# First value tile by fp32 matmuls, output groups turned by DMA, and earlier hand-over work

**Profiler page.** One profiled execution on the slowest core, in us unless ns is written; L12 is line 12 of the kernel. 1 busy time (PEld: TensorE's weight loads), 2 busy tenths in 40 slices (PEclk: granted clock), 3 DMA queues, 4 the chain that ended last, 5 costly groups with the idle time before them and its releaser, 6 DMA issues.

```text
span 1326.7 us, 29140 instructions
## 1 busy us (share of the span) xinstructions
PE 1278.7 (96%) x10944; PEld 706.7 (53%) x10944; DVE 997.7 (75%) x2270; ACT 782.9 (59%) x1327; POOL 800.4 (60%) x552
## 2 busy tenths in 40 slices
PE   3999999999998999999999999999999999999998
PEld 1454444444443445666666666666666666666543
DVE  7897488875565777888888888888888888888221
ACT  4646111112222147888888888888888888887600
POOL 0000124223333228898999899899899999989700
PEclk9999999999999999999999999999999999999999
DMA  7555956524555446567744333343463352331141
GB/s 291 207 173 124 241 172 208 174 79 148 193 158 168 134 106 76 74 95 117 105 138 129 101 102 97 121 143 98 138 207 91 120 167 91 97 90 54 63 147 54
DMA packets 149130, 175.44 MB, mean 132 GB/s; under 512 B 46080, under 2 KB 103424, under 8 KB 148992
## 3 DMA queue, kind: packets, MB, share of 16 engines
q1 hardware_dynamic: 132128, 157.33, 43.2%
q10 hardware_dynamic: 16864, 16.26, 3.8%
HBM read 113.38 MB, written 59.90 MB: 131 GB/s over the span
## 4 chain that ended last, share of the span: by engine, by line
PE 62%; DVE 19%; ACT 8%; issue 5%; ACTq 3%; DMA 1%; SPq 1%; POOL 0%; POOLq 0%; DVEq 0%
PE bank L223 8%; PE bank L224 8%; PE bank L225 8%; PE bank L1431 8%; PE bank L706 7%; PE bank L1459 5%; PE bank L1460 5%; PE bank L1081 4%; PE bank L1082 4%; PE bank L1083 4%; DVE arena L937 3%; ACTq L757 3%; DVE arena L726 2%; ACT arena L1286 2%; DVE arena L1355 1%
## 5 line engine op out<-in xcount | busy, mean ns | idle before, releaser
L1212 POOL TENSOR_TENSOR arena<-arena 128x768 f16<-128x768 f32 x384 | 621.5, 1648 | 83.8 <-DVE arena L1355 72.9
L1286 ACT ACTIVATE arena<-bank 128x512 f32<-128x512 f32 x448 | 263.3, 588 | 78.9 <-PE bank L1431 78.5
L723 DVE CUSTOM_DVE_ANT_0 bank<-bank,arena 128x128 f32<-128x128 f32 (+3 forms) x512 | 242.8, 500 | 85.6 <-PE bank L706 85.4
L1293 ACT ACTIVATE arena<-arena 128x768 f16<-128x768 f32 (+1 forms) x320 | 248.4, 776 | 6.1
L223 PE MATMUL bank<-wslot,xnT_h 128*128 128x512 f16 x640 | 243.0, 380 | 2.1 <-ACT xnT_l L1270 1.2
L225 PE MATMUL bank<-wslot,xnT_l 128*128 128x512 f16 x640 | 242.0, 378 | 0.0
L224 PE MATMUL bank<-wslot,xnT_h 128*128 128x512 f16 x640 | 241.8, 378 | 0.0
L1431 PE MATMUL bank<-arena 98*128 98x128 f16 (+3 forms) x1152 | 221.3, 273 | 5.7 <-DMA arena<-arena 3.4
L706 PE MATMUL bank<-arena 96*128 96x512 f16 (+3 forms) x768 | 220.8, 327 | 1.5 <-DVE arena L726 0.3
L888 POOL TENSOR_TENSOR arena<-arena 128x512 f32<-128x512 f32 x32 | 52.4, 1637 | 248.3 <-DVE arena L960 248.2
L1081 PE MATMUL bank<-xnT_h,arena 128*128 128x512 f16 x512 | 194.8, 380 | 6.1 <-DVE arena L1058 3.7
(11 more groups left out here) (114 smaller groups left out, 1711.0 us busy)
## 6 DMA issues: line engine op xcount, KB each, us to landing
arena<-v_scr SPq DMA_DIRECT2D x64, 130.0 KB, 2.6
arena<-in_L_attn_x SPq DMA_DIRECT2D x16, 512.0 KB, 8.0
q_scr<-arena ACTq DMA_DIRECT2D x64, 128.0 KB
w_scr<-arena SPq DMA_DIRECT2D x32, 256.0 KB, 2.2
arena<-q_scr SPq DMA_DIRECT2D x64, 128.0 KB, 2.5
arena<-k_scr SPq DMA_DIRECT2D x64, 128.0 KB, 2.5
wslot<-w_scr SPq DMA_DIRECT2D x16, 512.0 KB, 4.3
arena<-in_L_attn_x SPq DMA_DIRECT2D x32, 256.0 KB, 3.2
```

Of the source, the lines that this page charges most:

```text
L1212: nc.gpsimd.tensor_tensor(p_l[:, n % 2, cs], p32[:, cs], p_h[:, n % 2, cs], ALU.subtract).then_inc(s_lop, 1)
L1286: act.activation(p32[:, 512 * u:512 * u + 512], src, ACT.Exp, scale=scale).then_inc(s_exp, 1)
L1293: act.activation(p_h[:, n % 2, at:end], p32[:, at:end], ACT.Copy).then_inc(s_hi, 1)
```

**Starting point.**

| what | value |
|---|---|
| time, median of 3 runs | 1330.09 us (1328.39 to 1330.99) |
| profiled execution: its own time, its span | 1328.53 us, 1326.7 us |
| TensorE matmuls busy | 1278.7 us, 96% |
| VectorE busy | 997.7 us, 75% |
| GpSimd busy | 800.4 us, 60% |
| ScalarE busy | 782.9 us, 59% |
| chain that ended last, by engine | PE 62%, DVE 19%, ACT 8%, issue 5% |

**Reference program.**

```python
xn = _layernorm(x, axis=-1)                       # x: (2, 1024, 1024) fp32
q = (xn @ wq).reshape(b, s, H, HD)                # H = 32, HD = 32
k = (xn @ wk).reshape(b, s, H, HD)
v = (xn @ wv).reshape(b, s, H, HD)
q, k = _apply_rotary(q, cos, sin), _apply_rotary(k, cos, sin)
scores = jnp.einsum('bqhd,bkhd->bhqk', q, k) * scale
scores = jnp.where(causal[None, None], scores, jnp.finfo(scores.dtype).min)
probs = jax.nn.softmax(scores, axis=-1)
attn = jnp.einsum('bhqk,bkhd->bqhd', probs, v).reshape(b, s, d) @ wo
w = _dequantize(W_q, scale, zero)                 # int4 in groups of 64
out = x + attn + jnp.einsum('bsi,oi->bso', xn, w)
```

**Change tried.** In the first stage V of tile 0 is computed from the fp32 tile: TensorE transposes it in fp32, ScalarE copies it, and 16 fp32 matmuls multiply it with the unsplit wv. V of tile t then stands one pair of transpositions earlier in TensorE's order, and the last two transpositions stand between the halves of V of tile 7. In the second stage an unpacking step is cut in two halves at different chunks, the copy of the fp32 identity moves from chunk 25 to chunk 15, an Exp on one column stands at chunk 2, and the writes of chunk 30 go from ScalarE's queue to SyncE's. In the third stage groups 0 to 13 are no longer transposed by TensorE: groups 0 to 9 are written to DRAM unturned and turned by a transposing DMA when they are loaded back, groups 10 to 13 are turned by a transposing DMA from SBUF. Groups 14 and 15 stay as they were.

```diff
+BY_PE = 14
...
-    o_scr = nc.dram_tensor("o_scr", (10, P, 2, S), F16, kind="Internal").ap()
+    o_scr = nc.dram_tensor("o_scr", (10, 2, P, S), F16, kind="Internal").ap()
...
                         b = p // FIRST_T
-                        wait(pe, s_oTl[b], (64, 32)[b])
-                if p >= FIRST_T and c >= 2:
-
-                    wait(pe, s_oth, 9 + c)
-                    wait(pe, s_otl, 9 + c)
+                        wait(pe, s_oTl[b], (256, 64)[b])
+                if p >= FIRST_T and 2 <= c < BY_PE - 8:
+                    for r in range(2):
+                        wait(pe, s_om[r], 16 * (9 + c))
+                elif p >= FIRST_T and c >= 2:
+                    wait(pe, s_oth, 9 + c - BY_PE)
+                    wait(pe, s_otl, 9 + c - BY_PE)
...
                 if n < 4:
                     wait(sp, s_wl, 2 * n + 2)
+                    if n < 3:
+                        wait(sp, s_vfirst, 2 * n + 2)
+                    else:
+                        wait(sp, s_v, 2)
...
+            def first_copy(k):
+                act.wait_ge(s_first, k + 1)
+                act.activation(xn32[:, 4 * k:4 * k + 4, :], banks[6 + k][:].rearrange("p (c s) -> p c s", s=P),
+                               ACT.Copy).then_inc(s_firstc, 1)
...
             deviation(0)
             normal(0)
+            first_copy(0)
+            first_copy(1)
             normal(1)
             act.wait_ge(s_wup, 1)
+            wv_high(0)
+            wv_high(1)
             transposed(0)
-            wv_high(0)
             transposed(1)
-            for c in range(1, 6):
+            deviation(1)
+            for c in range(2, IC):
                 wv_high(c)
-            deviation(1)
-            for c in range(6, IC):
-                wv_high(c)
+            v_high(0)
             normal(2)
             normal(3)
...
-                v_high(k - 1)
-            v_high(7)
+                v_high(k)
...
-            nc.vector.tensor_copy(tmp[:, 0:1], w_up[:, 2:3]).then_inc(s_wup, 1)
+            nc.vector.tensor_scalar(v_first_scale[:], w_up[:, 2:3], V_SCALE, None, ALU.mult).then_inc(s_wup, 1)
+            variance(1)
+            wv_low(0)
             transposed(0)
-            wv_low(0)
             transposed(1)
-            for c in range(1, 4):
+            wv_low(1)
+            wv_low(2)
+            inverse(1)
+            for c in range(3, IC):
                 wv_low(c)
-            variance(1)
-            for c in range(4, 6):
-                wv_low(c)
-            inverse(1)
-            for c in range(6, IC):
-                wv_low(c)
+            v_low(0)
             x_low(2)
             x_low(3)
...
-                v_low(k - 1)
+                v_low(k)
...
+            def first_transposes(k):
+                src = xt[:, 0].rearrange("p (m q a) -> p a m q", q=P, a=2)
+                for m in range(4):
+                    ins = pe.transpose(banks[6 + k][:, m * P:(m + 1) * P], src[:, k, m, :], ident_first)
+                ins.then_inc(s_first, 1)
+            def first_chunk(c):
+                wait(pe, s_firstc, c // 4 + 1)
+                wait(pe, s_wv[c // 2], 16)
+                for n in range(2):
+                    ins = pe.matmul(banks[4 + n][:], xn32[:, c, :], w_raw[:, c, 512 * n:512 * n + 512],
+                                    start=(c == 0), stop=(c == IC - 1))
+                    if c == IC - 1:
+                        ins.then_inc(s_v, 1)
+                if c < IC - 1:
+                    ins.then_inc(s_vfirst, 1)
...
+            pe.wait_ge(s_id, 4)
+            pe.wait_ge(s_xn, 1)
+            first_transposes(0)
+            first_transposes(1)
+            for c in range(4):
+                first_chunk(c)
             transposes(0)
             transposes(1)
-            pe.wait_ge(s_th, 1)
-            pe.wait_ge(s_tl, 1)
+            for c in range(4, IC):
+                first_chunk(c)
+            pe.wait_ge(s_th, 2)
+            pe.wait_ge(s_tl, 2)
             for c in range(IC):
                 pe.wait_ge(s_wh, c + 1)
                 pe.wait_ge(s_wl, c + 1)
                 for n in range(2):
-                    ins = v_chunk(0, n, c)
+                    ins = v_chunk(1, n, c)
                     if c == IC - 1:
                         ins.then_inc(s_v, 1)
-            for t in range(1, 8):
-                transposes(2 * t)
-                transposes(2 * t + 1)
+            for t in range(2, 8):
+                transposes(2 * t - 2)
+                transposes(2 * t - 1)
                 pe.wait_ge(s_th, t + 1)
                 pe.wait_ge(s_tl, t + 1)
                 for n in range(2):
                     wait(pe, s_vl0, 2 * (t - 2) + n + 1)
+                    if t == 7 and n == 1:
+                        transposes(14)
+                        transposes(15)
                     for c in range(IC):
                         ins = v_chunk(t, n, c)
                     ins.then_inc(s_v, 1)
...
-        UNPACK_AT = {2: 0, 5: 1, 8: 2, 11: 3}
+        UNPACK_AT = {2: (0, 0), 3: (0, 1), 5: (1, 0), 6: (1, 1), 8: (2, 0), 9: (2, 1), 10: (3, 0), 11: (3, 1)}
         WO_MAX_AT = {1: 0, 3: 1, 4: 2, 6: 3}
-        MAX_AT, SCALE_AT, FIRST_JOB, CONST_AT = 12, 13, 14, 25
+        MAX_AT, SCALE_AT, FIRST_JOB, IDENT_AT, CONST_AT = 12, 13, 14, 15, 25
...
-        def turned_group(n):
+        def moved_group(n):
             if n >= 7 and n % 4 == 3:
                 return (n - 7) // 4, 0
             if n >= 8 and n % 4 == 0:
                 return (n - 8) // 4, 1
             return None
+        def turned_group(n):
+            moved = moved_group(n)
+            return moved if moved is not None and moved[0] >= BY_PE else None
...
+                if n == 2:
+                    act.activation(sd[:, 0, 0:1], ve[:, 0, 0:1], ACT.Exp)
...
-                if n < NGRP * CH - 1:
+                if n < NGRP * CH - 2:
...
-                if n == CONST_AT:
+                if n == IDENT_AT:
                     nc.vector.tensor_copy(ident32, ident[:]).then_inc(s_i32, 1)
...
-            def load_oT(r, c0, n, t0):
-                g0 = c0 + 8 * (t0 // S)
-                sp.dma_start(xnT[r][:, c0:c0 + n, t0:t0 + S],
-                             o_scr[g0:g0 + n, :, r, :].rearrange("c p s -> p c s")).then_inc(s_oTl[t0 // S], 16)
-
-            def store_group(g):
-                wait(sp, s_oth, g + 1)
-                wait(sp, s_otl, g + 1)
-                sp.dma_start(o_scr[g], oT_s).then_inc(s_ow, 16)
+            def load_oT(r, g):
+                c, t0 = g % 8, S * (g // 8)
+                sp.dma_start_transpose(xnT[r][:, c, t0:t0 + S].rearrange("p (t s) -> p t s", s=P),
+                                       o_scr[g, r]).then_inc(s_oTl[g // 8], 16)
+            def move_group(g, r):
+                src = (o_h, o_l)[r]
+                wait(sp, (s_oh, s_ol)[r], g + 1)
+                if g < 10:
+                    sp.dma_start(o_scr[g, r], src).then_inc(s_om[r], 16)
+                else:
+                    wait(sp, s_f, FIRST_O)
+                    sp.dma_start_transpose(xnT[r][:, g - 8, S:2 * S].rearrange("p (t s) -> p t s", s=P),
+                                           src).then_inc(s_om[r], 16)
...
-            n = NGRP * CH - 1
-            wait(sp, s_rh, 2 * (n + 1))
-            wait(sp, s_rl, 2 * (n + 1))
-            for part, src in ((0, rh), (1, rl)):
-                for ab in range(2):
-                    chunk_out(sp, n, part, ab, src[:, n % 2, ab])
+            for n in (NGRP * CH - 2, NGRP * CH - 1):
+                wait(sp, s_rh, 2 * (n + 1))
+                wait(sp, s_rl, 2 * (n + 1))
+                for part, src in ((0, rh), (1, rl)):
+                    for ab in range(2):
+                        chunk_out(sp, n, part, ab, src[:, n % 2, ab])
...
                     wait(sp, s_f, 40)
-                    wait(sp, s_ow, 16 * 8)
-                    load_oT((n - 39) // 2, 4 * ((n - 39) % 2), 4, 0)
+                    for r in range(2):
+                        wait(sp, s_om[r], 16 * 8)
+                        for g in range(2 * (n - 39), 2 * (n - 39) + 2):
+                            load_oT(r, g)
                 if 48 <= n < 50:
                     wait(sp, s_f, 48)
-                    wait(sp, s_ow, 16 * 10)
-                    load_oT(n - 48, 0, 2, S)
+                    for r in range(2):
+                        wait(sp, s_om[r], 16 * 10)
+                        load_oT(r, n - 40)
                 if n + 1 < PAIRS:
                     max_rows(n + 1)
                 if n + AHEAD - 1 < FIRST_T:
                     store_piece(n + AHEAD - 1)
-                if n >= 9 and n % 4 == 1 and (n - 9) // 4 < 10:
-                    store_group((n - 9) // 4)
+                if moved_group(n) is not None and moved_group(n)[0] < BY_PE:
+                    move_group(*moved_group(n))
...
             def group_low(g):
                 wait(pool, s_oh, g + 1)
-                wait(pool, s_ot, 2 * g)
```

(103 more changed lines are left out.)

**After the run.** The edit saved 1.2% of the run time.

The changed kernel took 1314.13 us (1310.39 to 1316.62, 4 runs) beside 1330.54 us (1328.39 to 1332.21) of the kernel before: a ratio of 0.9875, with a 95% interval of 0.9851 to 0.9900. On a second chip, where the kernel before takes about 1326 us, it took 1313.71 us, a ratio of 0.9899 (0.9881 to 0.9917). The forecast was 1302 us within 1286 to 1318, so the direction and the range held, and the gain of 16.4 us is not much over half of the 28 us that were summed.

The account below looks back on a forecast made before the run. The bound differs by stage: TensorE in attention (398 of 400 us busy), VectorE's in-order stream in the first stage. Gains of 8 + 5 + 2 + 1 + 12 = 28 us gave 1302 us, range 1286 to 1318.

Parts of the forecast that it names:

- Attention, forecast 12 us: Attention stage: 28 blocks of eight transpositions, 0.63 us each, 17.6 us in all, leave TensorE; 12 us taken as gain.
- the reason for the discount: Attention: 12 us taken of 17.6 because the transposing DMAs share one queue with the loads that each pair needs.
- the sentence that GpSimd at 91% leaves room: Attention: GpSimd, busy 364 of 400 us, was said to leave room for the 17.6 us of transpositions leaving TensorE.
- The way to the other side: Attention: 20 slow transposing DMAs hold SyncE's queue 4 us each, adding 80 us, about 1382 us; chance of slower 0.07.
- First stage, forecast 8 us: First stage: at least 5 us off behind VectorE's last low part, 8 us with some waits for TensorE gone.
- the step that said at least 5 us come off behind VectorE's last low part: End of first stage: half of V of tile 7 moves ahead of the last transpositions, after the low part at 108.4 us.
- The limit that the forecast named: First stage: VectorE's in-order stream does not get shorter, only its waits for TensorE can.
- Second stage, forecast 5 + 2 us: Second stage: moving the identity copy gives about 5 us; halving the unpacking steps gives 2, at most 2.5 us.
- that wait: Second stage: the identity copy held TensorE for 3.7 us and slowed about nine matmuls, 1.4 us more.
- Hand-over, forecast 1 us: Hand-over, summed between the second stage and attention: 1 us taken as gain.

**Why the prediction was right in direction and range, and high in the gain.**

**The main cause of the measured gain is that TensorE no longer transposes the output groups.** The kernel before with this part alone took 1315.51 us beside 1325.43 us, a ratio of 0.9919, while the whole change reached 0.9899 on the same chip. In the traces of the kernel before and the changed kernel the attention stage wins 10.9 us between pair 2 and pair 62, of 15.4 us in all. The copies of ScalarE left together with the transpositions, and no run parts the two; the trace of the kernel before speaks for TensorE. The first two windows are pairs 20 and 21 of the kernel before, the third is pair 21 of the changed kernel: stretch, length, busy us and instructions of PE, PEld, DVE, ACT and POOL, granted clock, DMA share, GB/s.

```profile
726.19:738.45 12.26, 12.17 (x136) 7.47 (x135) 10.69 (x28) 10.06 (x19) 11.50 (x9) 1.00 0.30 90
738.45:749.93 11.48, 11.48 (x128) 7.06 (x127) 9.84 (x28) 9.15 (x18) 10.30 (x8) 1.00 0.42 139
```

```profile
730.32:742.48 12.16, 11.82 (x128) 7.01 (x127) 10.67 (x28) 9.15 (x18) 11.40 (x9) 1.00 0.28 85
```

Pair 20 has eight more TensorE records than pair 21, takes 0.78 us longer, and TensorE idles only 0.09 us of it. Pair 21 of the changed kernel is long without such records, and TensorE idles 0.34 us in it; what makes it long comes next.

**Attention, forecast 12 us, measured 10.9: the size was about right by luck, and the reason for the discount was wrong.** The forecast took 17.6 us of transpositions off TensorE and discounted them because the transposing DMAs share a queue with the loads of each pair. The traces show another pair of numbers: before, the two pairs in four with a transposition took 12.25 us and the others 11.48, so a block cost 0.77 us and not 0.63, 1.54 us in four pairs. Afterwards one pair in four takes about 12.2 us again, and not for the DMAs: GpSimd, with 372 us busy of 400, is late by the 2.14 us of the low part of each group, its subtraction overlaps VectorE's copy of the last probabilities, and that copy takes 1.58 us in place of 0.75. TensorE's 28 waits for VectorE's maxima (L783, 5.1 us in all) are two in each of these 14 pairs. With the low part cut to 32 of 1024 columns from group 1 on, those pairs took 11.48 us and the kernel 1304.16 us, 9.5 us less than the changed kernel.

The long copy was there before the change too. In the kernel before it fell into a pair with a transposition, here pair 20:

```profile
727.02 1.60 DVE L1355 CAST arena<-arena 128x1152 f16<-128x1152 f32 x1
```

That pair took 12.26 us and pair 19, with a transposition and a copy of 0.75 us, 12.25, so the long copy cost nothing of its own there. With the transpositions gone it falls into the pair behind and costs about 0.7 us. So 28 blocks of 0.77 us, 21.6 us by this estimate, left TensorE, and the 14 long pairs took some 10 of them back. The step that failed is the sentence that GpSimd at 91% leaves room: it has the room on average, and not at the moment when it matters. The Trainium skill, "SBUF — State Buffer", section "Who interferes with whom", says that GpSimd and a VectorE copy in a two-port mode hold a shared pair of ports for a whole instruction and that the later one stands still. The trace agrees in its times, though no row shows the mode of the copy: in pair 21 of the changed kernel the copy begins at 731.15 us, GpSimd's subtraction ends at 732.11 us, and the copy ends 0.62 us behind that.

**The way to the other side, slow transposing DMAs ahead of the row maxima (1382 us), did not come.** The 20 loads in pairs 39 to 42, 48 and 49 took 3.6 to 6.0 us to land, 4.0 in the middle, but held SyncE's queue for only about 1.3 us each. In the changed kernel they made one pair 0.8 us longer in one execution and none in another; the most that any run shows is 2.3 us over pairs 40 to 42.

**First stage, forecast 8 us, measured 3.2.** V of tile 0 did go into time that was mostly idle, though its input was there only at 10.9 us: its fp32 matmuls ran from 12.7 to 29.9 us, and V of tiles 0 and 1 was done at 40.3 us, where before tile 0 alone was done at 41.5. But the step that said at least 5 us come off behind VectorE's last low part rested on a misread row. The low part that ended at 108.4 us was that of tile 13. This is the timeline of the kernel before at the end of the stage:

```profile
115.31 2.35 DVE L433 TENSOR_TENSOR arena<-arena 128x1024 f16<-128x1024 f32 x2
...
119.46 1.95 PE L537 MATMUL bank<-ident,arena 128*128 128x128 f16 x32
```

The last two low parts ended at 117.7 us, and TensorE, busy with V of tile 6, came to them at 119.5 without a wait. TensorE set the end of the stage, so up to a whole tile of V, 10.4 us, was to be had, and most of it was lost elsewhere: one tile ahead, V of tile 2 came to its input 7.4 us too early, because the copies of that input stood behind the third group's variance on VectorE and its deviation on ScalarE. Before, 10.4 us of other matmuls had covered that wait. With the copies put first, V of tile 2 began at 42.6 us, the stage ended 7.8 us earlier than before, and the kernel took 1309.26 us, 4.5 us less than the changed kernel. The limit that the forecast named is there as well, but small: with either order of the copies TensorE waits 2.3 us for VectorE's low parts at the end of the stage, beside 0.6 us before.

**Second stage, forecast 5 + 2 us: both terms came, and a stall that was not in the sum took 6.4 us back.** From chunk 14 to 28, where the identity copy was moved, the lead grew by 5.5 us; the matmuls behind that wait had begun 0.43 us apart, not 0.38 as the forecast read from the first two. Until chunk 11, where the unpacking steps were cut in halves, it grew by 2.5 us. But the schedule also put the last step at chunk 10 in place of 11, right behind the third step, whose end frees the buffers for its inputs. VectorE stood 5.95 us for that DMA, TensorE idled 4.55 us and then began some matmuls 0.43 us apart in place of 0.22. With the last step at chunks 11 and 12 the stall was gone and the kernel took 1308.37 us, 5.3 us less. The forecast looked at how much VectorE does in a chunk and not at when the inputs of its next step can arrive.

**Hand-over, forecast 1 us, measured -0.7.** From chunk 28 to pair 2 the lead fell from 4.9 to 4.2 us; TensorE still waits for the row maxima by DMA there (3.7 us, 3.4 before). The difference is within what two executions differ by in this stretch: with the output groups moved alone and the hand-over as it was, the lead grew by 2.9 us there. What part the writes of chunk 30 and the Exp at chunk 2 have was not tried.

**The sum.** 3.2 + 2.5 - 6.4 + 5.5 - 0.7 + 10.9 + 0.3 (tail) = 15.3 us, which is the 15.4 us between the spans. With the two stalls of the first stages removed together the kernel took 1303.63 us, 10.1 us less than the changed kernel: those two are most of what the forecast of 28 us had too much.

**What to carry to other kernels.**

When an engine gets ahead, look at each thing it comes to earlier and ask what stands in front of that thing on the in-order engine that makes it; the wait was hidden by the very work that was moved. When a step of a chain over one set of buffers is moved, its earliest time is the end of the step before plus the fetch, not the free time of the engine that runs it. A mean busy share of 91% does not say that an engine is out of the way: check whether its late instructions overlap those of the engine that it can block.

**What the runs showed of the hardware.**

- A fp32 matmul of 128x512 took four times a fp16 one. In the changed kernel's timeline of TensorE, eight of them (16 records) took about 6.9 us, 0.86 us each, where fp16 ones start 0.22 us apart. V of a tile thus costs TensorE 13.8 us in fp32 (16 matmuls) and 10.4 us in fp16 parts (48 matmuls):

```profile
12.70 8.67 PE L565 MATMUL bank<-arena 128*128 128x512 f32 x16
...
22.99 7.08 PE L565 MATMUL bank<-arena 128*128 128x512 f32 x16
29.91 0.38 PE L586 MATMUL bank<-wslot,xnT_h 128*128 128x512 f16 x1
```

- A transposing DMA was not as quick as a plain one. Between 936 and 985 us of the changed kernel (issuing queue, count, KB each where told, median us from issue to landing) it took 3.9 to 4.0 us for 128x1024 fp16 values, which are 256 KB, beside 2.8 to 3.1 us of plain transfers of that size; an issue also held SyncE's queue for 1.3 us, a plain one in most cases for 0.4 to 0.6. The Trainium skill, "Advanced Engine Details and Errata", section "X-Bar Transpose (TRN2)", says they are as fast as regular ones; here the measurement decides, though what they share the queue with differs.

```profile
arena<-in_L_attn_x SPq DMA_DIRECT2D x4, 256.0 KB, 3.1
y_scr<-arena SPq DMA_DIRECT2D x4, 256.0 KB, 2.8
...
xnT_h<-o_scr SPq DMA_TRANSPOSE x8, 3.9
xnT_l<-o_scr SPq DMA_TRANSPOSE x8, 4.0
```

- The same program can end differently. In two executions of the changed kernel, one on each chip, TensorE idled the same 2.2 us in one stretch of the tail, and only in the second was the granted clock below full speed there, 0.91. The two lines are windows, one of each execution: stretch, length, busy us and instructions of PE, PEld, DVE, ACT and POOL, granted clock, DMA share, GB/s. From pair 63's first exponential to the end the first took 89.50 us, the second 91.17.

```profile
1245.00:1265.00 20.00, 17.80 (x94) 8.43 (x93) 5.57 (x9) 3.23 (x4) 2.74 (x2) 1.00 0.50 162
```

```profile
1245.00:1265.00 20.00, 17.80 (x86) 8.10 (x85) 4.98 (x7) 3.10 (x3) 2.57 (x2) 0.91 0.44 133
```
